# A two-network graph kernel in split float32: transposed probabilities replaced by shifted column scores on TensorE, high halves first in every product, and new orders of all engines

## Chip, core and metric

The kernel runs on one core of a Trainium2 chip. The metric is the device time of one execution in microseconds (us); lower is better. Before the change the median of three runs is 2085.77 us (2084.09 to 2086.56).

## What is computed

32 graphs of 256 nodes with 384 features pass two attention layers (L0) and two convolution layers (L1), with a residual and a layer norm after each pair. Cut to what matters:

```python
# L0, layers 0 and 1 of the kernel
u = (h @ (h @ W_left.T).T / temper) * upper_and_diagonal(adj) + (h @ (h @ W_right.T).T / temper) * lower(adj.T)
e = jnp.exp(u) * adj
ctx = e / e.sum(2) @ (h @ W_lin.T + b_lin)
h = relu(layer_norm(ctx))
x = layernorm(x + h)                     # after layer 1
# L1, layers 2 and 3 of the kernel
u = h @ h.T / temper                     # symmetric
a = softmax(u) * adj
attn = a / (a.sum(-1) + 1e-10)
ctx = (attn * upper) @ hl + diag(attn) * hs + (attn * lower) @ hr   # hl, hs, hr = h @ W.T + b
h = relu(layer_norm(ctx))
out = layernorm(x + h)                   # after layer 3
```

## The kernel before

A turn `i` of the main loop handles a pair of graphs, streams `s` = 0 and 1; there are 16 turns. Each graph is two row tiles of 128 nodes, and the features are three chunks of 128. Every float32 factor is kept as a high half (rounded to `fp32r`) and a low half (the rest). `product` (line 367) makes one product of three matmul passes: high by high, high by low, low by high. ScalarE (ACT) rounds a result to its high half out of PSUM, and VectorE (DVE) subtracts for the low half and so frees the bank.

A work item is written `stage/layer/stream/part`; a trailing `-` in the table means that it belongs to the pair before. The table `PROGRAMS` lists for each of the four compute engines, in which order its items stand; nothing else orders them, and each engine runs its list strictly in order with semaphore waits. TensorE's items are `project` (18 matmuls of 256 columns), `value`, `value_left`, `value_self` and `value_right` (9 of 384; the bias is put into the bank first by ACT's item `seed_...`), `score` (layers 0 and 1: 9 of 384 a part; layers 2 and 3: 18 of 256), `context` (12 or 18 of 386), `turn` (six 128x128 transposes of the normed features) and `turn_probs`. Products of the `GEMMS` kinds go round four PSUM banks `gemm_ps`; `turn_ps` is one buffer of two banks, and whoever writes it next waits for `turn_free`.

In a convolution layer a score passes this chain: `score` into a `gemm_ps` bank (TensorE), `row_max` (DVE, line 769), two exponentials with the row maximum as bias and the row sum collected (ACT, line 647), `mask_probs` into the buffer `work`, of tile `arena` (DVE, line 779), `turn_probs` (TensorE, line 468: six transposes into `turn_ps`), the copy to the high half (ACT, line 653), the low half (DVE, line 953), and `context`.

```python
for b in range(6):
    last = nc.tensor.transpose(turn_out(b), work[s][:, tile(b)], ident[:, :])
```

`product` runs the passes chunk by chunk (high-high, high-low, low-high), except where it is given late passes: then these stand last, behind a second wait. Before the change `project` and `values` wait for both halves of the features (`featured`) before their first matmul.

For the first pair the 36 chunks of the weights come in by DMA and are split by ACT (line 567) and DVE (line 702) in between the items; a four-slot ring holds the later chunks.

Of the kernel before, what the change touches and what calls it, by code (L numbers as in the profile page):

```python
# [28 lines left out]
TURN, TURN_PROBS, CONTEXT = "turn", "turn_probs", "context"  # L29
# [10 lines left out]
        context/2/0- value_self/2/1/1- value_self/2/1/0- value_left/2/1/0- value_right/2/1/0- turn/2/0-  # L40
        score/2/1- value_right/2/1/1- value_left/2/1/1- value_left/3/0/0- turn_probs/2/1- score/3/0-
        context/2/1- value_self/3/0/0- value_right/3/0/0- value_right/3/0/1- turn/2/1- value_left/3/0/1-
        value_self/3/0/1- score/3/1- turn_probs/3/0- value_self/3/1/1- context/3/0- value_left/3/1/1-
        value_right/3/1/1- project/0/0/1 value_left/3/1/0- turn_probs/3/1- project/0/0/2 value_right/3/1/0-
        project/0/0/0 value_self/3/1/0- score/0/0/0 value/0/0/0 context/3/1- value/0/0/1 score/0/0/1 value/0/1/1
        project/0/1/1 context/0/0 project/0/1/2 project/0/1/0 turn/0/0 value/0/1/0 score/0/1/0 score/0/1/1
        project/1/0/0 project/1/0/2 context/0/1 project/1/0/1 value/1/0/1 turn/0/1 score/1/0/0 score/1/0/1
        value/1/0/0 project/1/1/0 context/1/0 project/1/1/1 project/1/1/2 value/1/1/0 score/1/1/0 score/1/1/1
        turn/1/0 value/1/1/1 score/2/0 context/1/1 value_right/2/0/0 value_self/2/0/0 value_left/2/0/1
        value_right/2/0/1 turn_probs/2/0 value_left/2/0/0 value_self/2/0/1 turn/1/1  # L50
    """,
    "act": """
        seed_value_left/3/0/0- score/2/1- value_right/2/1/1- value_left/2/1/1- value_left/3/0/0-
        seed_value_right/3/0/0- turn_probs/2/1- seed_value_self/3/0/0- seed_value_right/3/0/1- score/3/0-
        seed_value_left/3/0/1- value_self/3/0/0- seed_value_self/3/0/1- norm/2/1- value_right/3/0/0- turn/2/1-
# [29 lines left out]
    """,  # L85
    "pool": """
        attend/1/0- context/1/0- stats/1/0- context/1/1- stats/1/1- attend/1/1- merge/2/0- merge/2/1- merge/3/0-
        stats/3/0- merge/3/1- context/0/0 stats/3/1- context/0/1
    """,
}  # L90

# [70 lines left out]
def build(nc, x_d, xT_d, adj_d, adjT_d, w_d, bias_d, lncol_d, lnrow_d, out_d):  # L162
    ctx = ExitStack()
    with ctx:
# [133 lines left out]
        def plain(layer):  # L298

            return layer in (-1, 1)  # L300
# [756 lines left out]
```

## Time and profile before

| | us |
|---|---|
| median of 3 runs | 2085.77 |
| the profiled execution, device time | 2085.27 |
| its span, first to last instruction | 2083.5 |
| TensorE (PE) busy | 2041.2 (98%), 13252 matmuls |
| VectorE (DVE) busy | 1506.8 (72%) |
| ScalarE (ACT) busy | 1059.9 (51%) |
| GpSimd (POOL) busy | 207.3 (10%) |

The device time is 1.8 us longer than the span. Matmuls overlap, and their ends are modelled, so the busy share of PE is high even where it waits a little; the distance between the starts of two neighbours tells more. The mean granted clock of TensorE is 0.997 of full speed. The pattern of a pair repeats every 127.7 us.

### The profile page before, as it was taken

Reading aid. Unit: us, or ns where it says so; the run is one execution under the profiler, and the core shown is the slowest. Engines: PE = TensorE matmul, PEld = TensorE weight load, DVE = VectorE, ACT = ScalarE, POOL = GpSimd, SP = SyncE. Lnnn points to the kernel's source line nnn. Section 1 sums busy time; section 2 is a strip of 40 time slices with the busy share of each in tenths; the row PEclk is TensorE's granted clock in tenths of the full one; section 3 lists DMA queues with packets and bytes.
Section 4 is the critical chain, followed back from the end, with each engine's and each line's share of the span. In section 5 each row is a group of like instructions: output and inputs, shape, how many; then the busy total and the mean of one; then the engine's idle time right before and its main releaser. Section 6 shows DMA issues by size and latency. Waiting matters only on the chain.

```text
span 2083.5 us, 36228 instructions
## 1 busy us (share of the span) xinstructions
PE 2041.2 (98%) x13252; PEld 1999.2 (96%) x13252; DVE 1506.8 (72%) x4173; ACT 1059.9 (51%) x2309; POOL 207.3 (10%) x427
## 2 busy tenths in 40 slices
PE   7999999999999999999999999999999999999996
PEld 7999999999999999999999999999999999999996
DVE  6867677676777767777677776767767677676776
ACT  5564544546454454544545545455464544546454
POOL 0101001010010100101010110110101001010010
PEclk9999999999999999999999999999999999999999
DMA  6110010100101010010100101001010010101100
GB/s 205 54 50 20 24 46 16 54 16 31 39 16 54 16 46 24 17 54 24 39 24 16 54 24 47 16 22 56 16 52 18 24 47 16 54 16 31 39 1 16
DMA packets 62255, 74.70 MB, mean 36 GB/s; under 512 B 3840, under 2 KB 61824, under 8 KB 61952
## 3 DMA queue, kind: packets, MB, share of 16 engines
q1 hardware_dynamic: 62080, 72.37, 10.7%
q8 instruction: 109, 1.79, 0.3%
q14 instruction: 66, 0.54, 0.1%
HBM read 59.77 MB, written 12.58 MB: 35 GB/s over the span
## 4 chain that ended last, share of the span: by engine, by line
PE 90%; DVE 7%; issue 2%; ACT 1%; DMA 1%; DVEq 0%; POOL 0%; SPq 0%; ACTq 0%; POOLq 0%
PE gemm_ps L381 67%; PE ctx_ps L381 17%; PE turn_ps L488 4%; PE turn_ps L473 2%; DVE arena L868 1%; DVE small L806 1%; DVE arena L843 1%; DVE arena L857 1%; DVE scores L762 1%; DVE arena L791 1%; DVE val L711 0%; DMA x_mid<-w_dram 0%; ACT val L587 0%; DVE probsT L765 0%; DVE probsT L788 0%
## 5 line engine op out<-in xcount | busy, mean ns | idle before, releaser
L381 PE MATMUL gemm_ps<-w_hi,hT 128*128 128x384 f32 x3072 | 847.1, 341 | 4.8 <-ACT gemm_ps L582 4.8
L381 PEld LDWEIGHTS gemm_ps<-w_hi,hT 128*128 128x128 f32 x3072 | 562.9, 188 | 8.3 <-issue 8.3
L381 PE MATMUL gemm_ps<-w_lo,hT 128*128 128x384 f32 x1536 | 519.0, 338 | 0.0
L381 PE MATMUL gemm_ps<-hT,w_hi 128*128 128x256 f32 x2304 | 420.0, 283 | 7.2 <-DVE hT L720 7.2
L381 PEld LDWEIGHTS gemm_ps<-hT,w_hi 128*128 128x128 f32 x2304 | 362.5, 189 | 8.0 <-issue 7.9
L381 PE MATMUL gemm_ps<-hT,w_lo 128*128 128x256 f32 x1152 | 325.8, 283 | 0.0
L1001 POOL TENSOR_TENSOR small<-small,exps 128x2 f32<-128x2 f32 x192 | 142.6, 743 | 1705.8 <-DVE small L925 866.9
L582 ACT COPY gemm_ps<-bias_rows 128x384 f32<-128x384 f32 x512 | 243.6, 488 | 119.4 <-DVE val L711 73.6
L381 PEld LDWEIGHTS gemm_ps<-w_lo,hT 128*128 128x128 f32 x1536 | 288.8, 188 | 0.0
L381 PE MATMUL ctx_ps<-val,probsT 128*128 128x386 f32 x1344 | 282.6, 341 | 4.9 <-DVE probsT L765 4.7
L381 PEld LDWEIGHTS ctx_ps<-val,probsT 128*128 128x128 f32 x1344 | 234.3, 189 | 11.9 <-DVE probsT L765 8.3
L587 ACT CAST proj<-gemm_ps 128x512 fp32r<-128x512 f32 x192 | 112.7, 587 | 239.6 <-PE gemm_ps L381 238.7
L711 DVE TENSOR_TENSOR val<-gemm_ps,val 128x384 fp32r<-128x384 f32 x256 | 141.2, 552 | 122.8 <-ACT val L587 122.8
L381 PEld LDWEIGHTS gemm_ps<-hT,w_lo 128*128 128x128 f32 x1152 | 217.8, 189 | 0.0
L381 PE MATMUL gemm_ps<-proj,hT 128*128 128x384 f32 x1152 | 216.3, 339 | 0.7 <-ACT proj L587 0.7
L587 ACT CAST val<-gemm_ps 128x384 fp32r<-128x384 f32 x256 | 122.8, 480 | 179.8 <-PE gemm_ps L381 178.9
L381 PEld LDWEIGHTS gemm_ps<-proj,hT 128*128 128x128 f32 x1152 | 202.2, 189 | 0.9 <-ACT proj L587 0.9
L711 DVE TENSOR_TENSOR proj<-gemm_ps,proj 128x512 fp32r<-128x512 f32 x192 | 128.9, 684 | 39.3 <-ACT proj L587 37.5
L381 PE MATMUL gemm_ps<-hT 128*128 128x256 f32 x1152 | 154.2, 286 | 0.0
L381 PE MATMUL ctx_ps<-val_r,probsT 128*128 128x386 f32 x576 | 143.9, 340 | 4.5 <-DVE val_r L711 3.0
L381 PEld LDWEIGHTS gemm_ps<-hT 128*128 128x128 f32 x1152 | 144.7, 191 | 2.5 <-DVE hT L723 2.4
L806 DVE BATCH_NORM_STATS2 small<-arena 128x6 f32<-128x384 f32 x256 | 129.7, 548 | 2.5 <-issue 0.2
(91 smaller groups left out, 2369.4 us busy)
## 6 DMA issues: line engine op xcount, KB each, us to landing
x_in<-x_dram SPq DMA_DIRECT2D x32, 384.0 KB, 3.2
out_dram<-arena SPq DMA_DIRECT2D x32, 384.0 KB, 2.4
arena<-xT_dram SPq DMA_DIRECT2D x30, 384.0 KB, 3.2
adj<-adj_dram SPq DMA_DIRECT2D x32, 256.0 KB, 2.7
adjT<-adjT_dram SPq DMA_DIRECT2D x32, 256.0 KB, 3.0
sym<-adjT_dram SPq DMA_DIRECT2D x32, 256.0 KB, 3.7
x_mid<-w_dram SPq DMA_DIRECT2D x28, 192.0 KB, 2.4
arena<-w_dram SPq DMA_DIRECT2D x8, 192.0 KB, 5.0
```

The costliest lines, as they stand in the source:

```text
L381: ins = nc.tensor.matmul(out, st, mv, start=(fresh and done == 0), stop=(done == len(first + last) - 1), skip_group_check=not fresh)
L473: last = nc.tensor.transpose(turn_out(b), work[s][:, tile(b)], ident[:, :])
L488: last = nc.tensor.transpose(turn_ps[:, c * S + r * P:c * S + (r + 1) * P], src[:, r, tile(c)], ident[:, :])
L582: nc.scalar.copy(gemm_ps[k % GEMM_BANKS][:, 0:D], bias_rows[:, SEEDED[item[0]](item[1]), :])\
L587: nc.scalar.copy(dst, product_of(i, item)[:, 0:width]).then_inc(hi_done, 1)
L711: vec.tensor_tensor(lo, gemm_ps[k % GEMM_BANKS][:, 0:width], hi, ALU.subtract)\
L762: step(vec.tensor_tensor(blocks_flat(scores[s]), blocks_flat(scores[s]), blocks_flat(adjT[s]), ALU.mult))
L791: vec.tensor_tensor(p[:, r, 0:2, :], e_diag.unsqueeze(1).to_broadcast([P, 2, P]), tri, ALU.mult)
L806: step(vec.bn_stats(stats(s, r), src(r)))
L843: ins = vec.scalar_tensor_tensor(z[s][:, r, :], src(r), mean(s, r), ln_rows[:, l // 2, 0, :], ALU.subtract, ALU.mult)
L857: step(vec.scalar_tensor_tensor(z[s][:, r, :], z[s][:, r, :], col(s, RS + r, 1), ln_rows[:, l // 2, 1, :], ALU.mult, ALU.add))
L1001: gp.tensor_tensor(dst, src, exponent, ALU.pow).then_inc(pow_done, 1)
```

## The change

1. **Scores shifted by column maxima.** The convolution score is symmetric, so row maxima are column maxima too. `score` of layers 2 and 3 now goes into `turn_ps` instead of a `gemm_ps` bank. DVE's `row_max` also rounds the negated maxima to `fp32r` and writes them as two diagonal blocks (a product of `ident` and the maxima, 128x256). ACT still runs the two exponentials for the row sums, into `work`. A new TensorE item `shift` multiplies a tile of ones with the diagonals, two matmuls of 256 columns that accumulate into `turn_ps`: every score is now lowered by the maximum of its column. A new ACT item `attend` of layers 2 and 3 takes one exponential of 512 columns, which by symmetry is the transposed softmax numerator. `mask_probs` multiplies it, and ACT (`probs`, high half) and DVE (low half) read `work` in SBUF. The six transposes a score are gone.
2. **High halves first.** `project`, `values` and `context` run all matmuls that need high halves of what came last, and only then wait for low halves. In `context` the two row tiles alternate. Number and sizes of the matmuls of these products stay.
3. **Masks.** The triangular masks are written over `adj` instead of `adjT` by GpSimd, item `mask`; the host prepares one of the three mask arrays, and DVE's 128x512 predicated copy becomes two of 128x128.
4. **Orders.** All four lists are new. The next pair's transposed input, which lands in `work`, is loaded after the low half of `probs/3` and no longer after `turn_probs/3`.

```diff
-        turn/1/0 value/1/1/1 score/2/0 context/1/1 value_right/2/0/0 value_self/2/0/0 value_left/2/0/1
+        turn/1/0 value/1/1/0 score/2/0 context/1/1 value_self/2/0/0 shift/2/0 value_left/2/0/0 value_right/2/0/1
...
-                    sp.wait_ge(turn_filled, TURN_AT[i - 1, (TURN_PROBS, LAYERS - 1, s, 0)] + 1)
+                    sp.wait_ge(probs_lo[s], 2 * i)
...
+                for k in range(KC):
+                    featured_hi(i, item, k)
+                    for half, (to, w) in enumerate(sides):
+                        for part, st in enumerate(weight(w, k, tile(g))):
+                            nc.tensor.matmul(to, st, hT[s][:, 0, k, :], start=(k + half + part == 0), stop=False,
+                                             skip_group_check=True)
                 featured(i, item)
...
+                for k in range(KC):
+                    for to, w in sides:
+                        last = nc.tensor.matmul(to, w_hi[:, w, k, tile(g)], hT[s][:, 1, k, :], start=False,
+                                                stop=(k == KC - 1), skip_group_check=True)
...
             def score_convolution(i, item):
                 _, l, s, _ = item
-                out = bank(i, item)
+                if TURN_AT[i, item]:
+                    pe.wait_ge(turn_free, TURN_AT[i, item])
+                out = turn_ps[:, 0:BANK]
...
+            def shift_scores(i, item):
+
+                _, l, s, _ = item
+                pe.wait_ge(shift_ready, i * 4 + nth(item) - 4 + 1)
+                pe.wait_ge(sums_done, i * 4 + nth(item) - 4 + 1)
+                for r in range(ROWS):
+                    last = nc.tensor.matmul(turn_ps[:, r * S:(r + 1) * S], ones[:, :], probsT[s][:, 0, 0:S],
+                                            start=False, stop=True, skip_group_check=True)
+                last.then_inc(shifted, 1)
...
+                for r in range(ROWS):
+                    passes(r, 0, 1)
+                    if r == 0:
+                        if l < 2:
+                            pe.wait_ge(probsT_ready, i * 4 + n + 1)
+                        else:
+                            pe.wait_ge(probs_lo[s], 2 * i + l - 1)
+                    passes(r, 1, 0).then_inc(ctx_filled, 1)
...
+                elif stage == ATTEND and l >= 2:
+                    act.wait_ge(shifted, i * 4 + n - 4 + 1)
+                    nc.scalar.activation(scores[s][:, :, :].rearrange("p r j -> p (r j)"), turn_ps[:, 0:BANK],
+                                         ACT.Exp, scale=SCALE).then_inc(turn_free, 1)
...
-                vec.tensor_scalar(col(s, NMAX), col(s, MAXV), -SCALE, None, ALU.mult).then_inc(max_ready, 1)
+                step(vec.tensor_scalar(maxima[:, s, :], col(s, MAXV), -1.0, None, ALU.mult))
+                settle()
+                vec.tensor_scalar(col(s, NMAX), maxima[:, s, :], SCALE, None, ALU.mult).then_inc(max_ready, 1)
+                at = probsT[s][:, 0, 0:S].rearrange("p (r j) -> p r j", r=ROWS)
+                vec.tensor_tensor(at, ident[:, :].unsqueeze(1).to_broadcast([P, ROWS, P]),
+                                  maxima[:, s, :].unsqueeze(2).to_broadcast([P, ROWS, P]), ALU.mult)\
+                   .then_inc(shift_ready, 1)
```

TensorE where layer 2 of stream 0 begins, before (`score/1/1`, `turn/1/0`, `value/1/1/1`, `score/2/0`, `context/1/1`), and then after the change:

```order
L381 MATMUL gemm_ps<-proj,hT 128x384 x18
L488 MATMUL turn_ps<-ident,x_mid 128x128 x6
L381 MATMUL gemm_ps<-w_hi,hT 128x384
L381 MATMUL gemm_ps<-w_lo,hT 128x384
L381 MATMUL gemm_ps<-w_hi,hT 128x384 x2
L381 MATMUL gemm_ps<-w_lo,hT 128x384
L381 MATMUL gemm_ps<-w_hi,hT 128x384 x2
L381 MATMUL gemm_ps<-w_lo,hT 128x384
L381 MATMUL gemm_ps<-w_hi,hT 128x384
L381 MATMUL gemm_ps<-hT 128x256 x18
L381 MATMUL ctx_ps<-val,probsT 128x386 x12
```

```order
L391 MATMUL gemm_ps<-proj,hT 128x384 x18
L507 MATMUL turn_ps<-ident,x_mid 128x128 x6
L391 MATMUL gemm_ps<-w_hi,hT 128x384
L391 MATMUL gemm_ps<-w_lo,hT 128x384
L391 MATMUL gemm_ps<-w_hi,hT 128x384
L391 MATMUL gemm_ps<-w_lo,hT 128x384
L391 MATMUL gemm_ps<-w_hi,hT 128x384
L391 MATMUL gemm_ps<-w_lo,hT 128x384
L391 MATMUL gemm_ps<-w_hi,hT 128x384 x3
L391 MATMUL turn_ps<-hT 128x256 x18
L525 MATMUL ctx_ps<-val,probsT 128x386 x12
```

The items stand alike, but the score now writes `turn_ps`, the buffer that the six transposes one item earlier have filled; and in the value product the three low-half matmuls moved to the end.

VectorE in the same place, before and after (from the low half of `attend/1/1` on; `L774` and `L803` are the row maxima of `score/2/0`):

```order
L767 TENSOR_TENSOR probsT<-scores,probsT 128x512
L774 TENSOR_REDUCE small<-gemm_ps 128x2
L777 TENSOR_SCALAR small<-small 128x2
L806 BN_STATS small<-ctx_ps 128x6 x2
L810 BN_AGGR small<-small 128x2 x2
L882 TENSOR_SCALAR small<-ctx_ps 128x2
```

```order
L797 TENSOR_TENSOR probsT<-scores,probsT 128x512
L738 TENSOR_TENSOR val<-gemm_ps,val 128x384
L803 TENSOR_REDUCE small<-turn_ps 128x2
L806 TENSOR_SCALAR maxima<-small 128x2
L808 TENSOR_SCALAR small<-maxima 128x2
L810 TENSOR_TENSOR probsT<-ident,maxima 128x256
L841 BN_STATS small<-ctx_ps 128x6 x2
```

One small operation and the 128x256 diagonal were added behind the maxima, and the low half of `value/1/1/0` moved ahead of them.

ScalarE at the end of the program, layer 3 of stream 1 of the last pair, before and after (`L582`, `L605`: a bias put into a bank; `L636`, `L659`: `value_self`; `L653`, `L679`: high half of the probabilities):

```order
L647 ACTIVATE scores,small<-gemm_ps,small 128x256 x2
L587 CAST val<-gemm_ps 128x384
L582 COPY gemm_ps<-bias_rows 128x384
L587 CAST val_r<-gemm_ps 128x384
L587 CAST val<-gemm_ps 128x384
L582 COPY gemm_ps<-bias_rows 128x384
L653 CAST probsT<-turn_ps 128x768
L587 CAST val_r<-gemm_ps 128x384
L582 COPY gemm_ps<-bias_rows 128x384
L636 COPY arena<-gemm_ps 128x384
```

```order
L673 ACTIVATE arena,small<-turn_ps,small 128x256 x2
L659 COPY arena<-gemm_ps 128x384
L605 COPY gemm_ps<-bias_rows 128x384
L662 ACTIVATE scores<-turn_ps 128x512
L679 CAST probsT<-arena 128x768
L659 COPY arena<-gemm_ps 128x384
L605 COPY gemm_ps<-bias_rows 128x384
L610 CAST val<-gemm_ps 128x384
L605 COPY gemm_ps<-bias_rows 128x384
L610 CAST val_r<-gemm_ps 128x384
```

The last two bias copies moved behind the high half of the probabilities, which waits for the shift, the exponential and the mask.

## Rows read from the trace of the kernel before

**Rows 1.** The page: busy time by engine; the chain's shares by engine.

```profile
PE 2041.2 (98%) x13252; PEld 1999.2 (96%) x13252; DVE 1506.8 (72%) x4173; ACT 1059.9 (51%) x2309; POOL 207.3 (10%) x427
...
PE 90%; DVE 7%; issue 2%; ACT 1%; DMA 1%; DVEq 0%; POOL 0%; SPq 0%; ACTq 0%; POOLq 0%
```

**Rows 2.** Waits of PE: who waited for whom, us in total, times, longest.

```profile
PE turn_ps L473 <- DVE arena L793: 5.0, 16, 0.4
```

**Rows 3.** Timeline of PE: start, us, instruction, count; a score, then `turn_probs`.

```profile
1025.34 2.32 PE L381 MATMUL gemm_ps<-hT 128*128 128x256 f32 x18
1027.49 0.82 PE L473 MATMUL turn_ps<-ident,arena 128*128 128x128 f32 x6
1028.07 0.42 PE L381 MATMUL gemm_ps<-w_hi,hT 128*128 128x384 f32 x1
1028.33 0.34 PE L381 MATMUL gemm_ps<-w_lo,hT 128*128 128x384 f32 x1
1028.51 0.52 PE L381 MATMUL gemm_ps<-w_hi,hT 128*128 128x384 f32 x2
```

**Rows 4.** Timeline: three places where PE waits in every pair.

```profile
987.74 0.33 PE L381 MATMUL gemm_ps<-w_hi,hT 128*128 128x384 f32 x1
...
988.38 0.87 PE L473 MATMUL turn_ps<-ident,arena 128*128 128x128 f32 x6 [0.31 <-DVE arena L793]
...
992.29 0.84 PE L488 MATMUL turn_ps<-ident,x_mid 128*128 128x128 f32 x6
...
993.32 0.59 PE L381 MATMUL ctx_ps<-val_r,probsT 128*128 128x386 f32 x2 [0.19 <-DVE val_r L711]
...
1090.39 0.28 PE L381 MATMUL gemm_ps<-hT,w_lo 128*128 128x256 f32 x1
...
1090.83 2.40 PE L381 MATMUL ctx_ps<-val,probsT 128*128 128x386 f32 x12 [0.15 <-DVE probsT L765]
```

**Rows 5.** Timeline: from a score whose last matmul started at 1005.6 to its sums.

```profile
1005.90 0.69 DVE L774 TENSOR_REDUCE small<-gemm_ps 128x2 f32<-128x512 f32 x1 [1.74 <-PE gemm_ps L381]
...
1006.83 0.47 ACT L647 ACTIVATE scores<-gemm_ps,small 128x256 f32<-128x256 f32 x1 [0.17 <-DVE small L777]
...
1007.65 0.20 ACT L647 ACTIVATION_READ_ACCUMULATOR scores<-gemm_ps,small 128x1 f32 x1
```

**Rows 6.** Groups by line and shape: count, busy us, mean ns, idle before.

```profile
L953 DVE TENSOR_TENSOR probsT<-turn_ps,probsT 128x768 fp32r<-128x768 f32 x64 | 60.9, 952 | 36.3 <-ACT probsT L653 36.3
...
L791 DVE TENSOR_TENSOR arena<-scores,adjT 128x256 f32<-128x256 f32 x128 | 53.6, 419 | 0.0
...
L653 ACT CAST probsT<-turn_ps 128x768 fp32r<-128x768 f32 x64 | 51.4, 803 | 33.6 <-PE turn_ps L473 33.5
L641 ACT ACTIVATE scores<-scores 128x512 f32<-128x512 f32 x64 | 40.5, 633 | 65.3 <-DVE scores L755 65.2
```

**Rows 7.** Timelines of PE and DVE: `turn/1/0`, its low half, `score/2/0`.

```profile
974.46 0.96 PE L488 MATMUL turn_ps<-ident,x_mid 128*128 128x128 f32 x6
...
976.29 0.96 DVE L723 TENSOR_TENSOR hT<-turn_ps,hT 128x768 fp32r<-128x768 f32 x1 [0.19 <-ACT hT L605]
...
976.84 2.51 PE L381 MATMUL gemm_ps<-hT 128*128 128x256 f32 x18
```

**Rows 8.** Timeline of DVE after `score/2/0`: first, the only wait over 0.2 us, last.

```profile
979.82 0.68 DVE L774 TENSOR_REDUCE small<-gemm_ps 128x2 f32<-128x512 f32 x1
...
981.68 0.57 DVE L806 BATCH_NORM_STATS2 small<-ctx_ps 128x6 f32<-128x384 f32 x1 [0.42 <-PE ctx_ps L381]
...
992.53 0.54 DVE L711 TENSOR_TENSOR val_r<-gemm_ps,val_r 128x384 fp32r<-128x384 f32 x1
```

**Rows 9.** Timeline of the start: weight chunks, and PE behind them.

```profile
25.09 1.01 ACT L567 CAST w_hi<-x_mid 128x384 fp32r<-128x384 f32 x2 [3.29 <-DMA x_mid<-w_dram]
...
26.63 0.41 PE L381 MATMUL gemm_ps<-w_hi,hT 128*128 128x384 f32 x1 [3.34 <-ACT gemm_ps L582]
```

**Rows 10.** Timeline of the end: the longest of three waits of PE there.

```profile
2067.37 0.60 PE L381 MATMUL ctx_ps<-val_r,probsT 128*128 128x386 f32 x2 [1.49 <-issue]
```

More of the change, by code:

```diff
@@ L39 @@
     "pe": """
[L40 to L44, printed above, removed]
@@ L50 @@
-        value_right/2/0/1 turn_probs/2/0 value_left/2/0/0 value_self/2/0/1 turn/1/1
+        turn/2/1- value_self/3/0/0- context/3/0- value_left/3/1/0- value_right/3/1/0- score/3/1-
+        value_self/3/1/0- project/0/0/1 shift/3/1- project/0/0/0 value_self/3/1/1- project/0/0/2 value/0/0/0
+        value_left/3/1/1- score/0/0/0 value_right/3/1/1- score/0/0/1 value/0/0/1 context/3/1- value/0/1/0
+        context/0/0 project/0/1/0 project/0/1/2 project/0/1/1 value/0/1/1 turn/0/0 score/0/1/0 score/0/1/1
@@ new lines @@
+        probs/3/0- seed_value_left/3/1/0- seed_value_right/3/1/0- turn/2/1- value_self/3/0/0-
+        seed_value_self/3/1/0- turn/in/0 value_left/3/1/0- value_right/3/1/0- score/3/1- project/0/0/1
+        value_self/3/1/0- seed_value_self/3/1/1- attend/3/1- project/0/0/0 seed_value/0/0/0 probs/3/1-
+        value_self/3/1/1- seed_value_left/3/1/1- value/0/0/0 project/0/0/2 value_left/3/1/1-
+        seed_value_right/3/1/1- value_right/3/1/1- seed_value/0/0/1 turn/in/1 finish/3/0- value/0/0/1 attend/0/0
@@ L82 @@
-        project/1/1/2 stats/1/0 finish/1/0 value/1/1/0 score/1/1/0 score/1/1/1 turn/1/0 value/1/1/1 attend/1/1
-        score/2/0 context/1/1 norm/1/1 value_right/2/0/0 resid/1/1 mask/2/0 stats/1/1 value_left/2/0/1
-        turn_probs/2/0 finish/1/1 value_left/2/0/0 value_right/2/0/1 turn/1/1 merge/2/0 value_left/2/1/0
+        finish/1/1- value_right/2/0/1- value_right/2/0/0- value_left/2/0/1- probs/2/0- turn/1/1- merge/2/0-
+        score/2/1- value_left/2/1/0- value_left/2/1/1- turn/2/0- mask/2/1- value_right/2/1/0- value_right/2/1/1-
@@ new lines @@
+        probs/2/1- value_left/3/0/0- score/3/0- merge/2/1- mask/3/0- value_right/3/0/0- value_left/3/0/1-
+        value_right/3/0/1- probs/3/0- turn/2/1- merge/3/0- score/3/1- turn/in/0 value_left/3/1/0- norm/3/0-
+        value_right/3/1/0- project/0/0/1 mask/3/1- project/0/0/0 resid/3/0- probs/3/1- project/0/0/2 value/0/0/0
+        value_left/3/1/1- stats/3/0- score/0/0/0 score/0/0/1 turn/in/1 value_right/3/1/1- value/0/0/1 attend/0/0
+        merge/3/1- context/0/0 norm/3/1- value/0/1/0 norm/0/0 project/0/1/0 resid/3/1- project/0/1/2
@@ L85 @@
+        project/0/1/1 value/0/1/1 stats/3/1- score/0/1/0 turn/0/0 score/0/1/1 attend/0/1 context/0/1
+        project/1/0/0 project/1/0/2 norm/0/1 project/1/0/1 score/1/0/0 value/1/0/1 score/1/0/1 turn/0/1
+        attend/1/0 value/1/0/0 project/1/1/2 context/1/0 norm/1/0 resid/1/0 project/1/1/1 project/1/1/0
+        stats/1/0 finish/1/0 score/1/1/0 value/1/1/1 score/1/1/1 turn/1/0 attend/1/1 value/1/1/0 score/2/0
+        context/1/1 norm/1/1 resid/1/1 value_left/2/0/0 stats/1/1 mask/2/0
     """,
```

226 lines of the change are left out of this document (105 added, 121 removed).

## The prediction

> **What bounds the kernel now.** I read the page first. PE is busy for 2041.2 of 2083.5 us, and 90% of the chain that ended last runs through it; DVE is at 72%, ACT at 51% [rows 1]. So the time is the number of PE's slots times their length, plus what PE waits. Then I read PE's timeline by the distance between starts, since the ends are modelled. Eighteen matmuls of 256 columns take 1027.49 - 1025.34 = 2.15 us, 0.119 us each; one of 384 columns takes 1028.51 - 1028.33 = 0.18 us [rows 3]. Last I looked for gaps in that rhythm. There are three in each pair. Ahead of `turn_probs/3/0` PE goes from 987.74 to 988.38, 0.64 us for a slot of 0.18, so it waits 0.46 us; that place is in the list of waits 16 times, once a pair [rows 2, 4]. Behind `turn/1/1` the six transposes hold PE for 993.32 - 992.29 = 1.03 us, where six undisturbed ones take 1028.07 - 1027.49 = 0.58: 0.45 us [rows 3, 4]. Ahead of `context/0/1` it is 0.44 for a slot of 0.12: 0.32 us [rows 4]. PE is the bound nearly everywhere, and a matmul saved is time saved as long as no new wait opens.
>
> The sum is made against the profiled execution, 2085.3 us of device time (span 2083.5, 1.8 around it). The median of three runs, 2085.77, is 0.5 higher, which I carry as nothing.
>
> **Part 1, PE's work.** A `turn_probs` takes from 1027.49 to the second matmul behind it, 1028.33, less one slot of 0.18: 0.66 us. The matmul right behind the transposes is 0.08 longer than usual, and that is part of their price [rows 3]. There are 2 layers x 2 streams x 16 pairs = 64: 42.2 us go. In their place come 64 x 2 matmuls of 256 columns with a 128x128 stationary operand, the shape of the score's own: 64 x 2 x 0.119 = 15.3 us. No trace shows this product. From below it is bounded by the slot of 0.119; from above by the 0.26 us against 0.18 that a matmul takes behind a change of kind [rows 3], which would make it 0.20 each, 25.6 us in all. I take the lower end, since the score's matmuls have the same shape, type and target. All other products keep number and size; only their order changes. Net -26.9 us (-16.6 at the other end).
>
> Here a rule of the Trainium skill speaks against the size of this gain: "TensorE: Matmul & The Clock Gate", section "Back-to-back issue gap", gives a warm isolated matmul N / 2.4 + 2.5 ns, so 56 ns for a transpose of 128 columns and 109 ns for one of 256. By it the change would be worth 64 x (6 x 0.056 - 2 x 0.109) = 7.6 us, an estimate from that page. The trace does not agree: the six transposes take 0.58 us, 0.096 each [rows 3].
>
> **Part 2, waits that go.** The three gaps above sit at places that the new lists no longer have in that form. `turn_probs` is gone. `context/0/1` finds its probabilities earlier, since ACT now takes `attend/0/1` straight after one finish. `context/2/0` follows `turn/1/1` with its value products split longer before. 0.46 + 0.45 + 0.32 = 1.23 us a pair. At `score/2/0` PE today takes 2.51 us for the 18 matmuls against 2.32 elsewhere [rows 3, 7], 0.19 more, a wait for the low half of `turn/1/0`; it is replaced by the next part's. 1.42 x 16 = 22.7 us go.
>
> **Part 3, waits that come.** (a) `turn_ps` now carries the score. `score/2/0` must wait until DVE has read the transposes of `turn/1/0` out of it, with one value product in between as before. In today's trace that read ends at 976.29 + 0.96 = 977.25, PE would see it at about 977.3, and PE gets there at 976.84 [rows 7]: 0.5 us a pair, 8 us. The five other reuses of `turn_ps` that follow closely have at least 1.6 us of products between them, and most over 3.
>
> (b) `shift` stands in PE's strict order, so everything behind it waits with it. Its chain today: the score's slots end at 1005.70; DVE's maxima run 1005.90 to 1006.59; the exponentials start at 1006.83 and the second sum is out at 1007.85 [rows 5]. That is 2.15 us; one more small operation of DVE and the semaphore make it 2.45. The 128x256 diagonal (0.42 us, as its kin [rows 6]) runs beside the exponentials and is ready earlier. The products between `score` and `shift` are 3.7 us at the two tightest places (`score/2/0`: 12 context matmuls and a value product; `score/3/1`: a value and a project product), 4.7 and 6.3 at the others. 1.2 us are to spare.
>
> (c) From `shift` to `context`: 0.24 shift, 0.2 semaphore, 0.63 exponential, about 1.5 for the mask (five operations, three of them 0.42 long), 0.80 for the high half [rows 6], 3.6 us with the semaphores. Between them stand 5.4 (`3/0`), 8.6, 9.1 and 18 us. At `3/0` ACT's `probs` stands behind the high half of the last value product, so it is done 4.9 us after the shift began, 0.7 ahead of PE. DVE is tighter. In today's trace it works from 979.82 to 993.07, from the maxima of `score/2/0` to the last value split before `context/2/0`, with one idle stretch of 0.42 us [rows 8]. The new list has the same operations there and 0.6 us more (the diagonal and a small one): 0.2 + 13.25 + 0.6 = 14.05 us after the score's end the low half is out, and PE comes to the low passes after 2.1 + 1.6 + 0.24 + 5 x 1.58 + 0.66 + 2.1 = 14.6. 0.55 us to spare. Had `context` not put its low passes last, it would be 2.1 us too late; that is where "high halves first" earns its keep.
>
> So some eight places a pair have 0.3 to 1.2 us to spare, each figure uncertain by half a us. I put 0.4 us a pair on them, 6.4 us; from below nothing, from above 0.3 us at each of the 64 shifts and 64 contexts, 38 us.
>
> **Part 4, ACT, GpSimd, DMA.** ACT gains 64 exponentials of 0.63 us, 40 us on 1060 [rows 1, 6], hidden at 51%. DVE gains 2.9 us a pair on 94. GpSimd's masks move to an engine that is 10% busy. The next pair's transposed input is asked for about 2 us later, with 10 us of PE's work to its use: nothing; if that cover were gone, it would cost what is missing of it in every pair.
>
> **Part 5, the ends.** At the start ACT stands before a weight chunk until 25.09, and PE until 26.63 [rows 9]. The new lists put `value/0/0/0` and two chunks before the high half of `project/0/0/2`, so PE reaches that wait with one product of 1.6 us less behind it: +1.5 us. At the end, in the last pair, the covers from a next pair are missing. ACT puts the bias of `value_left/3/1/1` into its bank only behind the high half of the probabilities: 4.5 us after the shift, when PE has done one product of 1.6: 2.7 us of wait; the next bias is 1.2 late, the context 0.8, the shift itself 0.9. 5.6 us, where three waits with 1.49 as the longest [rows 10] stand today, 2.9 in all: +3 us.
>
> **Sum.** 2085.3 - 26.9 - 22.7 + 8.0 + 6.4 + 1.5 + 3 = 2054.6, so 2055 us.
>
> **Rivals.**
> 1. *Nothing new waits.* The tight places hold, start and end are as before: 2055 - 6.4 - 4.5 = 2044. For it: DVE idles a quarter of the time. Against: it is just in this stretch that it does not.
> 2. *Small waits everywhere.* Each shift waits 0.3 us because DVE or ACT is in the middle of something when the maxima are due; 64 x 0.3 = 19: 2074. For it: operations of 0.5 to 1 us stand in front of nearly every one. Against: the 1.2 us to spare.
> 3. *Transposes are cheaper than they look.* The six move 768 columns, which at the rate of the 384-column product are 0.35 us; if the rest of their 0.66 is a change of kind that `shift` pays too, the gain is 64 x (0.35 - 0.24) = 7 us and not 27: 2075. The page named above points this way. Against: 0.58 us between starts in every undisturbed case.
> 4. *VectorE becomes the bound* between `score/2/0` and `context/2/0`: slower than before. If mask and splits there slip by one another (1.5 us of mask and four splits of 0.55, 3.7 us late), PE waits 3.1 us in each pair: 2055 + 50 = 2105. It decides from 0.55 + 30.7 / 16 = 2.5 us of lateness on. For it: the single 0.42 us of idleness in 13 us [rows 8]. Against: the set of operations stays nearly the same.
>
> **Chances.** Forecast (2047 to 2065) 0.49, rival 1 0.17, rival 2 0.16, rival 3 0.06, rival 4 and its milder forms 0.12. A measurement of this kernel can tell about 0.2%, 4 us, from no change. Faster than that 0.88, within it 0.04, slower 0.08; the last two are rival 4 and its milder forms. The range leaves out 1 in 10 on either side at most: 2042 to 2080.
>
> **What would show it.** PE: 13252 - 384 + 128 = 12996 matmuls, `shift` with 0.12 us between starts, and a normal slot behind it. A wait of 0.5 us ahead of `score/2/0` on DVE's read of `turn_ps`, once a pair. No repeated wait of PE ahead of `shift` or `context`. A pair that repeats every 125.5 us (127.7 - 1.7 - 0.5). At the end two waits on ACT's bias copies. The forecast is wrong if PE's waits for DVE recur beyond 0.4 us a pair, or if the matmuls with ones take more than their slot.

## The result, and the profile after the change

The changed kernel takes 2038.44 us (median of 4 runs, 2037.62 to 2040.54), beside 2085.91 us of the kernel before (4 runs). The ratio is 0.9774, 95% interval 0.9761 to 0.9787: 2.3% faster. The forecast was 2055 us with a range of 2042 to 2080. It had the sign and the large term right, but the time came out 17 us lower and below the range. The profiled execution after the change took 2037.62 us, against 2085.27 before: 47.65 us less, where 30.7 were forecast. Two single executions further below, of 2456 and 4778 us, were slow ones and enter no median or ratio here.

The page after the change, busy time by engine and the chain's shares, answers to [rows 1]:

```profile
PE 1997.6 (98%) x12996; PEld 1974.5 (97%) x12996; DVE 1528.4 (75%) x4398; ACT 1082.4 (53%) x2373; POOL 204.7 (10%) x425
...
PE 94%; DVE 3%; ACT 1%; DMA 1%; issue 1%; SPq 0%; POOL 0%; ACTq 0%; DVEq 0%; POOLq 0%
```

PE now holds 94% of the chain (90% before) and DVE 3% (7%). TensorE was the bound and is so even more. The waits of PE by whom it waited for (us in total, times, longest); what was [rows 2] is gone:

```profile
PE gemm_ps L438 <- ACT hT L624: 6.4, 1, 6.4
PE gemm_ps L391 <- ACT gemm_ps L605: 4.9, 4, 1.9
PE gemm_ps L391 <- ACT proj L610: 4.6, 1, 4.6
PE turn_ps L391 <- DVE hT L750: 3.2, 16, 0.2
```

Only the last one comes 16 times, once a pair: the score of layer 2 that waits for `turn/1/0`. The others lie in the first and the last pair. The timeline of PE there (start, us, instruction, count, idle before it) answers to [rows 7]; it runs on to `shift/2/0`, which answers to [rows 3]:

```profile
953.49 0.96 PE L507 MATMUL turn_ps<-ident,x_mid 128*128 128x128 f32 x6
...
955.44 0.70 PE L391 MATMUL gemm_ps<-w_hi,hT 128*128 128x384 f32 x3
956.33 2.42 PE L391 MATMUL turn_ps<-hT 128*128 128x256 f32 x18 [0.20 <-DVE hT L750]
958.59 2.29 PE L525 MATMUL ctx_ps<-val,probsT 128*128 128x386 f32 x12
...
962.30 0.39 PE L494 MATMUL turn_ps<-probsT,ones 128*128 128x256 f32 x2
962.53 0.33 PE L391 MATMUL gemm_ps<-w_hi,hT 128*128 128x384 f32 x1
962.70 0.34 PE L391 MATMUL gemm_ps<-w_lo,hT 128*128 128x384 f32 x1
...
970.45 0.82 PE L507 MATMUL turn_ps<-ident,x_mid 128*128 128x128 f32 x6
971.02 0.42 PE L525 MATMUL ctx_ps<-val_r,probsT 128*128 128x386 f32 x1
...
1077.98 0.96 PE L507 MATMUL turn_ps<-ident,x_mid 128*128 128x128 f32 x6
```

Four readings:
- The three matmuls from 955.44 on hold PE until 956.33, 0.89 us for three slots of 0.176: 0.36 us of wait. The score behind them takes 958.59 - 956.33 = 2.26 us for 18 slots of 0.119, 0.12 more, since the matmul behind a wait is about 0.1 us longer.
- The two matmuls with ones take 962.53 - 962.30 = 0.23 us, and the one behind them has its usual slot (0.17).
- The six transposes of `turn/1/1` hold PE for 971.02 - 970.45 = 0.57 us; they held it for 1.03 before [rows 4].
- From one `turn/1/0` to the next it is 124.49 us. Over 12 pairs in the middle the mean is 124.52, and 127.83 before: 3.31 us a pair, where the forecast had 2.20.

The same comparison place by place: the excess over undisturbed slots, the first matmul behind a wait included, as a mean of 12 or 13 pairs, in us a pair. It is worked out from the starts of all of PE's matmuls in both traces, and leaves out the 0.084 that belongs behind each block of transposes.

| place | before | forecast counted | after |
|---|---|---|---|
| `turn/1/0` | 0.32 | nothing | 0.44 |
| `turn_probs/2/0` | 0.52 | 0.46 | gone |
| `turn/1/1` | 0.51 | 0.45 | 0 |
| `turn/2/1` | 0.33 | nothing | 0 |
| `context/1/0` | 0.42 | 0.32 | 0.06 |
| `score/2/0` | 0.22 | 0.19 | 0.47 |
| `context/1/1` and a value product | 0.22 | nothing | 0 |
| sum | 2.54 | 1.42 | 0.97 |

Two of the forecast's places go by other names here. The transposes at 988.38 [rows 4] lie in PE's list between `score/2/0` (976.84) and `turn/1/1` (992.29), so they are `turn_probs/2/0` and not `turn_probs/3/0`. The context at 1090.83 [rows 4] follows `value/1/0/0` and `project/1/1/0`, so it is `context/1/0` and not `context/0/1`.

So PE's waits shrank by 1.57 us a pair and not by 0.52 (1.42 gone, 0.5 and 0.4 new). The rest of the 3.31 is the transposes: 2.63 us a pair with what they cost the matmul behind (4 x 0.573 + 4 x 0.085), against 0.93 for the eight matmuls with ones: 1.70 less. The two make 3.27; the last 0.04 us a pair is spread over slots and not placed. The place `turn/2/1`, which was not in the forecast, in the trace of before:

```profile
1021.01 0.34 PE L381 MATMUL gemm_ps<-w_hi,hT 128*128 128x384 f32 x1
1021.27 1.05 PE L488 MATMUL turn_ps<-ident,arena 128*128 128x128 f32 x6
1022.08 0.42 PE L381 MATMUL gemm_ps<-w_hi,hT 128*128 128x384 f32 x1
```

No idle time is printed, since the modelled ends cover it. Yet the six transposes take 1022.08 - 1021.27 = 0.81 us where undisturbed ones take 0.57, and they begin 0.08 late.

The end of the program, PE's waits in the last pair, answers to [rows 10]:

```profile
2008.47 0.69 PE L391 MATMUL gemm_ps<-w_hi,hT 128*128 128x384 f32 x3
2009.91 0.47 PE L494 MATMUL turn_ps<-probsT,ones 128*128 128x256 f32 x2 [0.75 <-ACT arena L673]
2010.57 0.44 PE L391 MATMUL gemm_ps<-w_hi,hT 128*128 128x384 f32 x1 [0.19 <-ACT gemm_ps L605]
2011.73 0.68 PE L391 MATMUL gemm_ps<-w_hi,hT 128*128 128x384 f32 x3
2014.28 0.44 PE L391 MATMUL gemm_ps<-w_hi,hT 128*128 128x384 f32 x1 [1.87 <-ACT gemm_ps L605]
2017.09 0.45 PE L391 MATMUL gemm_ps<-w_hi,hT 128*128 128x384 f32 x1 [0.96 <-ACT gemm_ps L605]
2019.70 0.42 PE L525 MATMUL ctx_ps<-val_r,probsT 128*128 128x386 f32 x1 [0.77 <-ACT val_r L610]
```

These are the four waits that the forecast named (0.9, 2.7, 1.2 and 0.8 us there) and a fifth one. The printed idle times add up to 4.5 us. The distances between starts give more, as for the longest: 2014.28 - 2011.73 = 2.55 us for three slots of 0.176, so 2.02 us of wait and not 1.87. By that reading the five are 0.91, 0.34, 2.02, 1.12 and 0.92 us, 5.3 in all, beside 5.6 in the forecast.

### The profile page after: what moved, and what is told of

It is laid out like the page before. It is cut to its first block, busy times and chain, and to the rows that moved or that the text cites. A ratio compares the mean times of both kernels' runs of the same rounds, so it can differ in the third digit from the quotient of the medians.

```text
span 2035.9 us, 36195 instructions
## 1 busy us (share of the span) xinstructions
PE 1997.6 (98%) x12996; PEld 1974.5 (97%) x12996; DVE 1528.4 (75%) x4398; ACT 1082.4 (53%) x2373; POOL 204.7 (10%) x425
## 4 chain that ended last, share of the span: by engine, by line
PE 94%; DVE 3%; ACT 1%; DMA 1%; issue 1%; SPq 0%; POOL 0%; ACTq 0%; DVEq 0%; POOLq 0%
PE gemm_ps L391 47%; PE ctx_ps L525 17%; PE gemm_ps L438 12%; PE turn_ps L391 7%; PE gemm_ps L443 6%; PE turn_ps L507 3%; DMA x_mid<-w_dram 1%; DVE hT L750 1%; PE turn_ps L494 1%; ACT hT L628 1%; DVE small L841 0%; DVE w_lo L729 0%; DVE proj L738 0%; DVE arena L903 0%; SPq L339 0%
## 5 line engine op out<-in xcount | busy, mean ns | idle before, releaser
L525 PE MATMUL ctx_ps<-val,probsT 128*128 128x386 f32 x1344 | 311.5, 340 | 0.8 <-DVE probsT L795 0.6
L438 PE MATMUL gemm_ps<-hT,w_hi 128*128 128x256 f32 x1152 | 283.6, 283 | 6.4 <-ACT hT L624 6.4
L438 PE MATMUL gemm_ps<-hT,w_lo 128*128 128x256 f32 x1152 | 283.3, 282 | 0.0
L605 ACT COPY gemm_ps<-bias_rows 128x384 f32<-128x384 f32 x512 | 240.5, 487 | 18.8 <-DVE val L738 17.8
L525 PEld LDWEIGHTS ctx_ps<-val,probsT 128*128 128x128 f32 x1344 | 239.3, 189 | 3.3 <-DVE probsT L795 1.0
L391 PE MATMUL gemm_ps<-proj,hT 128*128 128x384 f32 x1152 | 221.7, 341 | 5.4 <-ACT proj L610 4.6
L438 PEld LDWEIGHTS gemm_ps<-hT,w_hi 128*128 128x128 f32 x1152 | 218.4, 190 | 7.1 <-issue 7.1
L525 PE MATMUL ctx_ps<-val_r,probsT 128*128 128x386 f32 x576 | 175.7, 341 | 0.8 <-ACT val_r L610 0.8
L443 PE MATMUL gemm_ps<-hT,w_hi 128*128 128x256 f32 x1152 | 168.8, 282 | 0.0
L391 PE MATMUL turn_ps<-hT 128*128 128x256 f32 x1152 | 149.7, 284 | 3.2 <-DVE hT L750 3.2
L391 PEld LDWEIGHTS turn_ps<-hT 128*128 128x128 f32 x1152 | 144.6, 190 | 8.4 <-DVE hT L750 8.4
```

The source lines that it names most:

```text
L391: ins = nc.tensor.matmul(out, st, mv, start=(fresh and done == 0), stop=(done == len(first + last) - 1), skip_group_check=not fresh)
L438: nc.tensor.matmul(to, st, hT[s][:, 0, k, :], start=(k + half + part == 0), stop=False, skip_group_check=True)
L443: last = nc.tensor.matmul(to, w_hi[:, w, k, tile(g)], hT[s][:, 1, k, :], start=False, stop=(k == KC - 1), skip_group_check=True)
L525: last = nc.tensor.matmul(ctx_ps[:, r, 0:VW], probsT[s][:, p, tile(block)], buf[:, v, j, :], start=(p + v + m == 0), stop=(p == 1 and m == ...
L605: nc.scalar.copy(gemm_ps[k % GEMM_BANKS][:, 0:D], bias_rows[:, SEEDED[item[0]](item[1]), :])\
```

## Experiments

All are compared with the kernel before on the same chip (2085.64 to 2085.83 us there). The changed kernel was not run again beside them: "more" and "less" refer to its 2038.44 us, which stood beside 2085.91. The theory: two parts that add up, PE's work (transposes against ones, 27 us) and PE's waits (25 us), with some 5 us lost at start and end. The main rival: the transposes are cheap, and what is gained is a matter of waits alone.

**The ones twice.** The two matmuls are issued once more into the spare bank of `turn_ps`.

```diff
+                for r in range(ROWS):
+                    nc.tensor.matmul(turn_ps[:, BANK + r * S:BANK + (r + 1) * S], ones[:, :], probsT[s][:, 0, 0:S],
+                                     start=True, stop=True, skip_group_check=True)
                 for r in range(ROWS):
                     last = nc.tensor.matmul(turn_ps[:, r * S:(r + 1) * S], ones[:, :], probsT[s][:, 0, 0:S],
```

> The changed kernel with every shift's two matmuls by ones issued twice, the added pair into the half of turn_ps that a score leaves free, so the result stays. Theory (PE is full, a matmul by ones costs its slot and nothing else): 64 x 2 x 0.118 = 15.1 us more than the changed kernel's 2038.4, so 2053.5, with 0.12 us between starts. Rival (the pairs fall into waits that PE has anyway, or a change of kind costs extra): under 5 us more, or over 22.

Measured 2056.5 us, ratio 0.9859 (0.9844 to 0.9874). The period grew by 0.94 us, eight slots of 0.118, 15.1 us in all. The profiled execution was 17.4 us longer than that of the changed kernel; the other 2.3 us are in two value products of the last pair:

```profile
2029.28 0.44 PE L391 MATMUL gemm_ps<-w_hi,hT 128*128 128x384 f32 x1 [2.07 <-ACT gemm_ps L608]
...
2030.30 0.53 PE L391 MATMUL gemm_ps<-w_hi,hT 128*128 128x384 f32 x1
2030.62 0.53 PE L391 MATMUL gemm_ps<-w_lo,hT 128*128 128x384 f32 x1
```

There 384 columns take 2030.62 - 2030.30 = 0.32 us instead of 0.176. The granted clock was 0.57 on average from 2029 to 2037 us and 1.00 on either side, so it fell to its lower level (1.2 GHz) behind that wait of 2.07 us. The matmuls with ones cost their slot and no more, as in the forecast.

**Six transposes put back.** Six transposes of `ident` into the spare bank ahead of the ones.

```diff
+                for b in range(6):
+                    nc.tensor.transpose(turn_ps[:, BANK + b % 4 * P:BANK + (b % 4 + 1) * P], ident[:, :], ident[:, :])
                 for r in range(ROWS):
                     last = nc.tensor.matmul(turn_ps[:, r * S:(r + 1) * S], ones[:, :], probsT[s][:, 0, 0:S],
```

> The changed kernel with six 128x128 transposes of the identity issued ahead of each shift's matmuls, into the free half of turn_ps; nobody waits for them and the result stays. It prices six transposes by themselves. Theory (0.58 us for six and 0.08 on the next matmul, as in the rows of before): 64 x 0.66 = 42 us more, 2080.6; a little less if the next matmul, by ones, doesn't pay the 0.08: 64 x 0.58 = 37. Rival 3 of the prediction (the six cost their 768 columns, 0.35 us): 64 x 0.35 = 22 us more, 2061.

Measured 2084.42 us (10 runs), ratio 0.9992 (0.9982 to 1.0001): 46 us more than the changed kernel; 16 x 2.68 = 43 of them are the pair's longer period, as the theory had it, and the rest lies at start and end. Timeline of PE:

```profile
983.74 0.82 PE L494 MATMUL turn_ps<-ident 128*128 128x128 f32 x6
984.31 0.48 PE L496 MATMUL turn_ps<-probsT,ones 128*128 128x256 f32 x2
984.63 0.33 PE L391 MATMUL gemm_ps<-w_hi,hT 128*128 128x384 f32 x1
```

The six take 0.57 us, and the ones behind them 0.32 instead of 0.23. Nor is part of this price a change of kind that the ones pay as well: without transposes ahead they run at their slot. The rival of cheap transposes falls. The Trainium skill, "TensorE: Matmul & The Clock Gate", section "Back-to-back issue gap", gives 56 ns for an isolated matmul of 128 columns, which the prediction used (0.34 us for six), and about 81 ns in a stream of weight loads and matmuls (0.49 for six, an estimate). The trace has 0.57, so the second figure is the nearer one, and both are below it.

**Context as before, in the new kernel.** The low halves of the values are waited for before the first matmul, and the row tiles come one after the other.

```diff
-                        pe.wait_ge(hi_done, HI_AT[i, (kind, l, s, r)] + 1)
+                        released(pe, i, (kind, l, s, r))
...
-                    passes(r, 0, 0)
-                for r in range(ROWS):
-                    for kind in kinds:
-                        released(pe, i, (kind, l, s, r))
-                for r in range(ROWS):
-                    passes(r, 0, 1)
+                    for m, (block, buf, j) in enumerate(terms(r)):
+                        for v in range(2):
+                            nc.tensor.matmul(ctx_ps[:, r, 0:VW], probsT[s][:, 0, tile(block)], buf[:, v, j, :],
+                                             start=(v + m == 0), stop=False, skip_group_check=True)
```

> The changed kernel with context as before: it waits for both halves of the value products first, and takes high by low right after high by high, row tile by row tile. Everything else is the changed kernel. Theory (high halves first in context is what keeps VectorE's queue off the path between score/2/0 and context/2/0, and it carries a good part of the gain that I missed): PE waits at least 0.5 us more in each pair at context/2/0, and some at context/3/0, 8 to 25 us more than 2038.4. Rival (the new orders alone hide it): within 3 us of 2038.4.

Measured 2077.78 us, ratio 0.9956 (0.9942 to 0.997): 39 us more, above either guess. PE's waits, by whom it waited for:

```profile
PE ctx_ps L544 <- DVE val_r L736: 15.1, 16, 1.4
PE ctx_ps L544 <- issue: 9.8, 16, 1.5
...
PE ctx_ps L544 <- DVE val L736: 5.4, 16, 0.6
```

(`issue`: the profile names nobody for whom PE waited.) By the distances between starts three contexts a pair wait: `context/3/1` 1.08 us, `context/1/0` 0.71 and `context/2/0` 0.57. The theory named `context/2/0` and `context/3/0`; the first does wait, the second does not.

**Projections and value products as before, in the new kernel.** Both wait for both halves of the features first.

```diff
-                sides = [(out[:, half * S:(half + 1) * S], 3 * l + 1 - half) for half in range(2)]
-                for k in range(KC):
-                    featured_hi(i, item, k)
...
+                featured(i, item)
+                for half in range(2):
+                    side = 1 - half
+                    last = product(out[:, half * S:(half + 1) * S],
+                                   [weight(3 * l + side, k, tile(g)) + features(s, k, slice(0, S)) for k in range(KC)],
+                                   fresh=(half == 0))
...
+                featured(i, item)
-                        (2,), lambda: featured(i, item), lambda k: featured_hi(i, item, k),
```

> The changed kernel with project and the value products as before: both halves of the features first, passes chunk by chunk. Theory (the products right behind a turn need the early start: value_left/3/0/0 and value_left/3/1/0 follow VectorE's last chunk by some tenths of a us): 0.2 to 1 us a pair more, 3 to 15 us above 2038.4. Rival (between a turn and the first product that uses it there are always other products long enough): within 3 us of 2038.4.

Measured 2090.3 us (9 runs), ratio 1.0021 (1.0011 to 1.003): 52 us more than the changed kernel and 0.2% slower than the kernel before. To see where, the two halves of the edit were run apart. The projections alone:

> The changed kernel with the projections alone written as before (whole features waited for, side after side); the value products keep their high halves first. Undoing both cost 52 us. Theory: the wait is that of the first projection behind turn/in, which needs the low half of the new activations, and the value products come later and are not touched: this kernel alone costs 45 to 52 us, 2083 to 2091, with a wait of 2 to 3 us once a pair at project/0/0. Rival: the two share it, 15 to 30 us each, 2053 to 2068.

Measured 2079.83 us, ratio 0.997 (0.9958 to 0.9981): 41 us more. PE's waits:

```profile
PE gemm_ps L391 <- DVE hT L741: 18.5, 16, 6.5
PE gemm_ps L391 <- DVE hT L749: 15.7, 31, 1.0
```

So three projections a pair wait, for 0.97, 0.81 and 0.54 us, and not one for 2 to 3 us: size near the theory, place not. `L741` splits the input features, `L749` those of layer 0. The value products alone:

> The changed kernel with the value products alone written as before (whole features waited for); the projections keep their high halves first. Theory: by the time a value product comes, the low half is there nearly everywhere (value_self/2/0/0 stands behind score/2/0 and shift/2/0 behind it), so 0 to 4 us, 2038 to 2042. Rival: the low half is late here too, 15 to 30 us, 2053 to 2068.

Measured 2047.73 us, ratio 0.9816 (0.98 to 0.9833): 9 us more, between theory and rival. One wait is new, 0.52 us and a longer matmul behind it. 41 + 9 makes 50 of the 52.

**High halves first alone, in the kernel before.** First the new `context`, then `project` and `values` as well, in the old lists and with the old transposes. In both kernels the third term of the convolution's `context` takes the block of the other row tile, as in the changed kernel. The old layout does not have it there, so these two kernels compute another result, and they show times only; number and shapes of the matmuls stay. VectorE also adds each row tile's sum by itself, one small operation more.

```diff
-                    for r in range(ROWS):
-                        released(pe, i, (LEFT, l, s, r))
-                        released(pe, i, (RIGHT, l, s, r))
...
+                    for kind in kinds:
+                        pe.wait_ge(hi_done, HI_AT[i, (kind, l, s, r)] + 1)
+                for r in range(ROWS):
...
+                    passes(r, 0, 0)
```

> The kernel before with context alone in the new manner (high halves of all first, row tiles in turn), with its own old orders and its transposes; each row tile's sum is read on its own, as in the changed kernel, since the first tile is handed back before the second is done. Theory (the old orders left one repeated wait that this can remove, 0.45 us behind turn/1/1 in each pair, and the other two wait for high halves): 7 us less than before, 2079. Rival (high halves first is by itself the larger part of the gain): 15 us less or more, 2071 or below.

Measured 2076.98 us, ratio 0.9957 (0.9943 to 0.9972).

> The kernel before with project, value products and context all in the new manner, with its own old orders and its transposes. Theory (old orders were made for the late start, so no more repeated wait goes with project and values): within 2 us of the run with context alone, about 2078. Rival (products gain by themselves, as they cost 52 us when undone in the new orders): 2060 or below.

Measured 2078.68 us, ratio 0.9967 (0.9955 to 0.998). The new `context` is worth 9 us in the old lists. It removes the wait behind `turn/1/1` (0.50 us a pair); those at `turn_probs/2/0`, `context/1/0`, `score/2/0` and `turn/2/1` stand in both kernels as before, within 0.06 us. The new projections and value products add nothing. In the new lists the same edits are worth 39 and 52 us.

`context/1/0` shows why. ACT and DVE now take `attend/1/0` ahead of `value/1/0/0`, where the old lists had it behind. With the old lists and the new `context` the wait there stays (0.42 us); with the new lists and the old `context` it is 0.71; with both it is 0.06. So the new list brings the probabilities earlier and the value's low half later (it is `val` that PE waits for in the trace with the old `context`), and high halves first is what can use that: the two cannot be priced apart.

**Work put behind PE's last wait.** `value_self/2/0/0` moves ahead of `score/2/0`, to cover the 0.47 us that are left there, `value_left/2/0/0` ahead of `shift/2/0`, and ACT's list follows.

```diff
-        turn/1/0 value/1/1/0 score/2/0 context/1/1 value_self/2/0/0 shift/2/0 value_left/2/0/0 value_right/2/0/1
+        turn/1/0 value/1/1/0 value_self/2/0/0 score/2/0 context/1/1 value_left/2/0/0 shift/2/0 value_right/2/0/1
```

> The changed kernel with one place of the lists changed: on TensorE value_self/2/0/0 now stands ahead of score/2/0 and value_left/2/0/0 ahead of shift/2/0, on ScalarE the copy of value_self/2/0/0 moves with it. That gives VectorE 1.6 us more to read the transposes of turn/1/0 out of turn_ps. Theory (the wait of 0.37 us there and the 0.10 us on the matmul behind it are paid in full in each pair, and the 1.2 us to spare before shift and 0.5 before context/2/0 stand): 16 x 0.47 = 7.5 us less than 2038.4, 2031. Rival (the stretch to context/2/0 is at VectorE's limit, so the wait moves to context/2/0): within 2 us of 2038.4, or slower.

Measured 2069.01 us, ratio 0.9921 (0.9906 to 0.9936): 31 us slower than the changed kernel. PE's waits:

```profile
PE gemm_ps L390 <- ACT gemm_ps L604: 19.6, 19, 1.9
PE turn_ps L506 <- DVE x_mid L865: 16.7, 19, 1.2
```

Two waits take the place of one. `value_self/2/0/0` waits 1.15 us for its bias, the last of three that ACT puts into banks behind `attend/1/1`. `context/1/1` now comes one product later, and its norm, residual and statistics are on the way to `turn/1/1`, which waits 1.12 us.

Then one more move, against the wait at `turn/1/0`: DVE takes `stats/1/0` before the low half of `project/1/1/0`, the lists of the experiment before kept. `finish/1/0`, which the expectation names too, stays behind that low half.

```diff
-        attend/1/0 value/1/0/0 project/1/1/2 context/1/0 norm/1/0 resid/1/0 project/1/1/1 project/1/1/0
-        stats/1/0 finish/1/0 score/1/1/0 value/1/1/1 score/1/1/1 turn/1/0 attend/1/1 value/1/1/0 score/2/0
+        attend/1/0 value/1/0/0 project/1/1/2 context/1/0 norm/1/0 resid/1/0 project/1/1/1 stats/1/0
+        project/1/1/0 finish/1/0 score/1/1/0 value/1/1/1 score/1/1/1 turn/1/0 attend/1/1 value/1/1/0 score/2/0
```

> The kernel of e6_score_later with one more move: VectorE takes the statistics and the finish of layer 1, stream 0 ahead of the low half of project/1/1/0. Theory (turn/1/0 waits 0.23 us in each pair for this finish): 3.7 us less than e6_score_later, 2027. Rival (the low half of project/1/1/0 comes too late for score/1/1/0 or its bank for the next product): no gain or up to 10 us more than e6_score_later.

Measured 2079.34 us, ratio 0.9972 (0.9962 to 0.9982). The wait at `turn/1/0` is gone, and a longer one stands before it, in `score/1/1/0`, 0.91 us in every pair:

```profile
PE gemm_ps L390 <- DVE proj L737: 12.5, 16, 1.3
```

**How much VectorE can be late.** The diagonal of the maxima is written twice, then four times.

```diff
+                for _ in range(3):
+                    step(vec.tensor_tensor(at, ident[:, :].unsqueeze(1).to_broadcast([P, ROWS, P]),
+                                           maxima[:, s, :].unsqueeze(2).to_broadcast([P, ROWS, P]), ALU.mult))
+                    settle()
```

(`range(1)` for the first.)

> The changed kernel with VectorE's write of the diagonal of maxima done twice, 0.42 us and its settling more, four times a pair (some 2.0 us more of VectorE a pair). In the trace of the changed kernel the diagonal stands ready 2.08, 2.77, 4.34 and 2.09 us before the shift that needs it. Theory: that slack takes it up, 0 to 4 us in all, 2038 to 2042. Rival (the forecast's allowance for tight places, 0.5 us at a shift): each shift or the context behind it passes the delay on, 4 x 0.5 x 16 = 32 us, 2070.

Measured 2041.77 us, ratio 0.9787 (0.9773 to 0.9802): 3 us more, which the two intervals do not separate from nothing; in the trace the period is 0.16 us longer, 2.5 us in all.

> The same written four times: some 1.5 us more at each of the four shifts, 6 us more of VectorE a pair (92 to 98 us busy of 124.5). Theory: still under the 2.08 us of slack at the shifts, but VectorE's other pieces in a stretch where it is nearly full come late, so 10 to 40 us: 2048 to 2078, with waits before context or score and none before the ones products. Rival: all of it is passed on, 4 x 1.5 x 16 = 96 us, 2134.

Measured 2068.35 us, ratio 0.9914 (0.9899 to 0.9929): 30 us more. Timelines of DVE and PE in this kernel; `L814` is the diagonal that counts:

```profile
972.06 1.34 DVE L811 TENSOR_TENSOR probsT<-ident,maxima 128x256 fp32r<-128x256 f32 x3
973.43 0.43 DVE L814 TENSOR_TENSOR probsT<-ident,maxima 128x256 fp32r<-128x256 f32 x1
973.77 1.02 DVE L845 BATCH_NORM_STATS2 small<-ctx_ps 128x6 f32<-128x384 f32 x2
...
983.28 0.85 PE L507 MATMUL turn_ps<-ident,x_mid 128*128 128x128 f32 x6 [0.41 <-DVE x_mid L870]
...
1026.75 0.28 PE L438 MATMUL gemm_ps<-hT,w_lo 128*128 128x256 f32 x1
1027.79 0.98 PE L443 MATMUL gemm_ps<-hT,w_hi 128*128 128x256 f32 x6 [0.76 <-DVE hT L747]
```

The diagonal is ready 0.70 us ahead of `shift/2/0`, where it was 2.08 us ahead in the changed kernel: 1.38 us later. No `shift` and no `context` waits in the main loop. `turn/1/1` does, 0.58 us, and the first projection of the next pair, 0.92 us and 0.10 of the matmul behind it. As means over 12 pairs:

- `turn/1/1` needs `x_mid`. DVE writes it 14.55 us after the start of `score/2/0`, and 13.50 in the changed kernel. Of the 1.05 us PE waits 0.58, so 0.47 were to spare.
- The projection needs the low half of the input features (`L747`), ready 6.02 us after the start of `score/3/1`, and 4.64 in the changed kernel. Of the 1.38 us PE waits 0.92, so 0.46 were to spare.

That settles the small cost of the double write too. It makes DVE 0.46 us later at the second place, all of the slack there, and costs 0.1 us a pair. The period of the fourfold write is 1.67 us longer, 27 us in all; the rest of the 30 lies in the last pair, where the granted clock was 0.51 from 2040 to 2054 us.

## Why the prediction missed, point by point

**What bounds the kernel: right.** Every term that moved was a slot or a wait of PE.

**Part 1, PE's work: right.** 26.9 us were forecast, 16 x 1.70 = 27.2 measured, and both halves of the price were confirmed on their own (ones 0.94 us a pair for eight, transposes 2.68 for 24). The other end of the bound, 0.20 us a matmul behind a change of kind, does not occur without transposes ahead.

**Part 2, waits that go: this is the step that failed.** It says "There are three in each pair", and counts 1.42 us with the place at `score/2/0`. The waits that went had cost 2.22 us a pair, so 0.80 us a pair, 12.8 us in all, was missing from the term. Two things were passed over. (1) Places where the page prints no idle time: `turn/2/1` (0.33) and two small ones (0.22). They were only to be seen in distances between starts, the very reading that the prediction had chosen, but it made it only where a wait was already large. `turn/1/0` (0.32) was passed over in the same way, but that wait did not go. (2) The matmul behind a wait is up to 0.11 us longer, and small waits stand ahead of the large ones; the four places counted at 1.42 cost 1.67. Times 16, each tenth of a us makes 1.6.

Part 2 also gave a reason for a place that it had misnamed. "`context/0/1` finds its probabilities earlier" speaks of `attend/0/1`, but the wait stood at `context/1/0`. That it went all the same is luck as far as the reason goes: by the runs above it takes the new lists, with `attend/1/0` earlier, and the new `context` together.

**Part 3, waits that come: mechanism and place right, the reserve too large.** (a) `score/2/0` waits for DVE's low half, once a pair, 0.47 us where 0.5 was forecast; 0.22 of it had been there before. (b) No `shift` waits in the main loop: the diagonals are ready 2.1 to 4.3 us ahead. (c) "0.4 us a pair" for the tight places: 0.06 came, at `context/1/0`. A slack that held had been booked as a cost. `turn/1/0`, which was not in the forecast, waits 0.12 us more than before. So 0.65 us a pair came, where 0.9 was forecast. The forecast left DVE 0.55 us to spare at `context/2/0`, and there was no wait there even with the late diagonal. What ran out first in that stretch, with 0.47 to spare, was `turn/1/1`, one item earlier and not in the forecast; that the two figures are close is luck. The sentence that without late low passes it "would be 2.1 us too late" at `context/2/0` was too large: 0.57 measured.

Of the distance between 2055 and 2038, 16 x 0.80 = 12.8 us are Part 2's and 16 x 0.25 = 4.0 Part 3's. The small rest cancels: 0.3 more in Part 1, 0.8 less at the ends, and the 0.04 us a pair that is not placed.

**Parts 4 and 5.** DVE and ACT absorbed their additions. Start and end together cost 47.65 = 16 x 3.31 - 5.3, so 5.3 us against 4.5. In the first pair `turn/1/0` starts 2.7 us later than before (82.22 against 79.48); at the end the waits came where they were named.

**Rivals.** *Nothing new waits* (2044) is nearest in time, but for no reason of its own: one new wait did come, and it too lacked the 0.80 us. *Small waits everywhere*: no shift waited. *Cheap transposes*: refuted by putting them back. *VectorE the bound*: DVE had to be made 1.38 us later four times a pair to lose 30 us, and even then PE did not wait where the rival had it.

**The range.** Its lower end was 2055 less the reserve, the ends and 2 us: it held errors of the new waits alone, and none of the count of the old ones. With Part 2 counted in full the same sum gives 2054.6 - 12.8 = 2041.8, on that edge.

What stays open: no list was undone alone, since the others are written to fit it. So why `turn/2/1` and `turn_probs/2/0` lost their waits is only argued. `turn_probs/2/0` is gone as an item, and the `shift` in its place has 2.1 us to spare. Between `context/2/1` and `turn/2/1` PE now has four products and a `shift` where it had three products (1000.31 - 990.55 = 9.8 us from start to start, against 1021.27 - 1013.26 = 8.0).

## What to carry to other kernels

Where one engine is busy at 98%, make the list of its waits from the distances between starts of all its instructions over several turns of the loop, not from printed idle times: here 1.1 of 2.5 us a turn lay where the profile prints no idle time or hardly any, or in the longer matmul behind a wait. Name each place from the engine's list before giving a reason for it. Count the longer instruction behind a wait with the wait. Book a tight place at zero as long as its slack is positive, and carry the doubt in the range, on both sides of it. And a reordering of passes by which operand is late is worth little on its own (9 us here) but 39 and 52 us under an order that leans on it, so price the two together.

## Not expected of the hardware

- A wait of PE costs more than its length: the matmul behind it starts its successor up to 0.11 us late (0.104 at `score/2/0` in the changed kernel, 0.106 at `context/1/0` in the one before).
- Six transposes of 128 columns take 0.57 us, as long as nearly five matmuls of 256 columns (0.118), and lengthen the one behind them by 0.085; two matmuls with a constant 128x128 stationary operand of ones leave no such trace.
- Near the end of the program, where PE waits a us or two at a time, the granted clock can fall to its lower level: 0.57 on average over 8 us with the ones twice, and 1.00 over the same products in the changed kernel. It cost 2.3 us there. The executions of one kernel differ by as much, and the longest of the changed kernel, 2040.54 us, has a mean granted clock of 0.995 where the shortest, 2037.62, has 0.997.
